# An image tokeniser and a linear-attention block with decay: the products for q and v, the scores and the turn of the outputs change places on TensorE, and the prologue is arranged anew

## The diff under test

- TensorE's order in a step: `make_q` and `make_v` go ahead of the scores and the own sums of the first chunk; `scores(c, 2)` goes between `inter(c, 1)` and `intra(c, 1)`; `turn` and `cumulate` go between `inter(c, 2)` and `intra(c, 2)`. ScalarE and VectorE take their work in an order that fits.
- The cumulated decays move to another bank, behind the scores of the second half of the heads, so other semaphores guard them.
- SyncE issues the loads of the text of group c+3 at the head of step c, before the q blocks' DMAs and the store.
- Prologue: VectorE, and not ScalarE, copies the first turned x; the bias parts are made later on ScalarE; the inner product, the element-wise product and the third layer of image batches 1 to 3, and the inner product and element-wise product of 4 to 7, come later; the statistics of group 1 come last in step -1 on VectorE.

```diff
--- before.py
+++ after.py
@@ -155,7 +155,7 @@
         v_ps = bankV[:, 0:TILES * VD].rearrange("p (t n) -> p t n", t=TILES)
-        cum_ps = bankV[:, TILES * VD:TILES * VD + TILES * H]
+        cum_ps = bankS[:, 1, HB * C:HB * C + TILES * H]
         sc_ps = bankS[:, :, 0:HB * C]
@@ -165,7 +165,7 @@
         gate_ps = [bankS[:, 0, :], bankN[:, 0, :], bankS[:, 0, :]]
-        inner_ps = [bankS[:, 1, :], bankN[:, 1, :], bankS[:, 1, :]]
+        inner_ps = [bankS[:, 1, :], bankN[:, 1, :], bankST[:, 1, :]]
         himg_ps = [bankV, bankST[:, 0, :], bankV]
@@ -261,6 +261,12 @@
                 n = c + 1
+                if 0 <= c and c + 3 < N_GROUPS:
+                    if c >= GROUPS:
+                        sp.wait_ge(s_h2, c - 2)
+                    load_text(c + 3)
+                    if c % GROUPS == 0:
+                        load_image(c + 3)
                 if 0 <= n < N_GROUPS:
@@ -273,12 +279,6 @@
                     store(c - 4)
-                if 0 <= c and c + 3 < N_GROUPS:
-                    if c >= GROUPS:
-                        sp.wait_ge(s_h2, c - 2)
-                    load_text(c + 3)
-                    if c % GROUPS == 0:
-                        load_image(c + 3)
             for r in range(GROUPS):
@@ -320,7 +320,6 @@
             image_gate(2)
-            image_inner(1)
             pe.wait_ge(cst_sem, 16)
@@ -329,13 +328,15 @@
                     pe.wait_ge(s_qfirst, 1)
-                    pe.wait_ge(s_u, 3)
+                    pe.wait_ge(s_mish, 3)
                 if j == 0:
...
                     pe.wait_ge(s_A, T)
+                if j == 0:
+                    pe.wait_ge(s_clip, g + 1)
                 if j == 0 and g > 1:
@@ -415,6 +416,7 @@
                     pe.wait_ge(s_himg, 2)
+                    pe.wait_ge(s_u, 3)
                 for half in (0, 1):
@@ -444,8 +446,6 @@
                 pe.wait_ge(s_oT, g + 1)
-                if g + 2 < N_GROUPS:
-                    pe.wait_ge(s_clip, g + 3)
                 pe.matmul(o_ps, ones_b[:, :], bias_o[:, None, :].broadcast_to([P, TILES, D]), start=True, stop=False,
@@ -463,7 +463,7 @@
                 if g > 0:
-                    pe.wait_ge(s_clip, g)
+                    pe.wait_ge(s_vc, g)
                 if g == 2:
@@ -486,10 +486,10 @@
                 pe.wait_ge(s_before, 3 * g + 3)
-                if g < 2:
-                    pe.wait_ge(s_vc, g + 1)
+                if g == 0:
+                    pe.wait_ge(s_u, 1)
                 else:
-                    pe.wait_ge(s_oT, g - 1)
+                    pe.wait_ge(s_A, TILES * g)
                 for half in (0, 1):
@@ -513,39 +513,42 @@
                     inter(c, 0)
-                    scores(c, 1)
-                    intra(c, 0)
                 if new:
...
                 if c == -1:
-                    image_inner(2)
+                    image_inner(1)
                 if cur:
-                    scores(c, 2)
+                    scores(c, 1)
+                    intra(c, 0)
                     add_state(c, 1)
                     inter(c, 1)
+                    scores(c, 2)
                     intra(c, 1)
...
                     make_k(n)
-                if old:
-                    turn(m)
                 if cur:
...
                     inter(c, 2)
-                    intra(c, 2)
+                if old:
+                    turn(m)
                 if new:
...
                 if c == -1:
-                    image_h(1)
+                    pe.wait_ge(s_parts, 2)
+                    image_inner(2)
+                if cur:
+                    intra(c, 2)
                 if new:
...
                 if c == 0:
-                    pe.wait_ge(s_clip, 2)
+                    pe.wait_ge(s_vc, 2)
                     image_h(2)
...
                     scores(n, 0)
+                    image_h(1)
                 if ahead:
@@ -576,7 +579,6 @@
             act.wait_ge(s_const, 1)
-            output_bias()
 
@@ -591,19 +593,20 @@
                     ins.then_inc(s_osq, 1)
-                if cur:
-                    relu_scores(c, 1)
                 if new:
...
                     act.activation(ez[r][:, :, :], v_ps[:, :, D:VD], ACT.Exp, scale=-1.0).then_inc(s_ez, 1)
+                if cur:
+                    relu_scores(c, 1)
+                if new:
                     act.activation(vs[r][:, :, :], v_ps[:, :, 0:D], ACT.Copy).then_inc(s_vc, 1)
+                    act.wait_ge(s_lam, 2 * n + 2)
+                    act.activation(L[r][:, :, :], er[r][:, :, :], ACT.Ln, scale=0.1, bias=base[:, 0:1]).then_inc(s_L, 1)
                 if cur:
...
                 if new:
-                    act.wait_ge(s_lam, 2 * n + 2)
-                    act.activation(L[r][:, :, :], er[r][:, :, :], ACT.Ln, scale=0.1, bias=base[:, 0:1]).then_inc(s_L, 1)
                     act.wait_ge(s_kps, n + 1)
@@ -621,9 +624,11 @@
                     relu_scores(n, 0)
-                if ahead:
+                if ahead and a > 0:
                     act.wait_ge(s_xTps, a + 1)
                     act.activation(xT[ar][:, :], xqk_ps, ACT.Copy, bias=1.0).then_inc(s_xT, 1)
+                if c == -1:
+                    output_bias()
                 if new and c >= 0:
@@ -758,23 +763,23 @@
                     dve.reciprocal(er[r][:, :, :], eu[r][:, :, :]).then_inc(s_lam, 1)
-                if ahead and not cur:
+                if c == -2:
                     ahead_statistics(a)
-                if c == -2:
                     fold_weights()
...
                     constants()
+                    dve.wait_ge(s_xTps, 1)
+                    dve.tensor_scalar(xT[0][:, :], xqk_ps, 1.0, None, ALU.add).then_inc(s_xT, 1)
+                if c == -1:
                     image_u(1)
-                if c == -1:
-                    image_u(2)
-                if cur:
-                    copy_state(c, 1)
                 if scaled:
...
                     ins.then_inc(s_t, 1)
+                if cur:
+                    copy_state(c, 1)
                 if new:
@@ -786,17 +791,19 @@
                                           ALU.add).then_inc(s_before, 1)
+                if cur:
+                    copy_state(c, 2)
+                if new:
                     dve.wait_ge(s_ke, n + 1)
                     dve.scalar_tensor_tensor(k[r][:, :], ek[r][:, :], 1.0, xqk_ps, ALU.min, ALU.max).then_inc(s_k, 1)
-                if cur:
-                    copy_state(c, 2)
-                if new:
                     dve.wait_ge(s_cum, n + 1)
...
                                       ALU.max, ALU.min).then_inc(s_clip, 1)
-                if c in (-1, 0):
-                    p0, np_ = IMAGE[c + 2]
-                    image_out(c + 2, himg[:, p0:p0 + np_, :])
+                if c == -1:
+                    image_u(2)
+                if c == 0:
+                    p0, np_ = IMAGE[2]
+                    image_out(2, himg[:, p0:p0 + np_, :])
                 if cur:
@@ -809,6 +816,10 @@
                                       vp[r][:, :, :, E:W1E].broadcast_to([P, TILES, H, E]), ALU.mult).then_inc(s_vp, 1)
+                if c == -1:
+                    p0, np_ = IMAGE[1]
+                    image_out(1, himg[:, p0:p0 + np_, :])
+                    ahead_statistics(a)
 
```

More of the change, by code:

```diff
@@ L788, in _ @@
                                           ALU.add).then_inc(s_before, 1)
-                    dve.wait_ge(s_ke, n + 1)
-                    dve.scalar_tensor_tensor(k[r][:, :], ek[r][:, :], 1.0, xqk_ps, ALU.min, ALU.max).then_inc(s_k, 1)
                 if cur:
@@ L793, in _ @@
                 if new:
+                    dve.wait_ge(s_ke, n + 1)
+                    dve.scalar_tensor_tensor(k[r][:, :], ek[r][:, :], 1.0, xqk_ps, ALU.min, ALU.max).then_inc(s_k, 1)
                     dve.wait_ge(s_cum, n + 1)
```

## What the kernel has to compute

```python
x_gate = g * jnp.tanh(jax.nn.softplus(g))            # g = first noisy layer
x = (x_gate * x_inner) @ W3_w.T + W3_b               # then the position code is added
...
q, k, v = jnp.split(x @ qkv_w.T + qkv_b, 3, axis=-1)
q = (jax.nn.elu(q) + 1.0) / math.sqrt(E)
k = jax.nn.elu(k) + 1.0
lambdas = 0.9 + 0.1 * jax.nn.sigmoid(x @ decay_w.T + decay_b)
log_lambda_cum = jnp.clip(jnp.cumsum(jnp.log(lambdas)[..., None], axis=1), -50.0, 50.0)
k_decayed = k * jnp.exp(-log_lambda_cum)
q_decayed = q * jnp.exp(log_lambda_cum)
memory_state = jnp.cumsum(jnp.einsum('blhe,blhf->blhef', k_decayed, v), axis=1)
k_sum_decayed = jnp.cumsum(k_decayed, axis=1)
num = jnp.einsum('blhe,blhef->blhf', q_decayed, memory_state)
den = jnp.einsum('blhe,blhe->blh', q_decayed, k_sum_decayed)[..., None] + 1e-06
out = (num / den).reshape(Bsz, Lsz, D) @ out_w.T + out_b
out = out * jax.lax.rsqrt(jnp.mean(out * out, axis=-1, keepdims=True) + EPS_NORM) * norm_scale
```

## Where the time went without the edit

| what | before |
|---|---|
| median of 3 runs | 296.37 us (294.49 to 298.35) |
| the profiled execution's own time | 295.97 us |
| its span in the trace | 294.1 us |
| busy: PE, PEld, DVE, ACT, POOL | 249.7, 189.7, 188.5, 168.3, 173.1 us |
| PE's busy share by fortieths of the span | 3777989999999999898999999999999998989500 |
| granted clock of PE, in tenths, by fortieths | 9999999999999999999999999999999999999955 |
| mean of one: GpSimd's powers, L836, 24 of them | 852 ns |
| mean of one: GpSimd's normalisation, L841, 72 of them, three a group | 472 ns |

### Profiler output for the unedited kernel

How to read it: one execution, slowest core, us unless ns; L and a number is a source line. 1 busy time by engine, 2 the same in 40 slices (tenths; PEclk the granted TensorE clock), 3 DMA queues, 4 the chain that set the end, 5 groups by cost and what they waited for, 6 DMA issues and landing times.

```text
span 294.1 us, 13797 instructions
## 1 busy us (share of the span) xinstructions
PE 249.7 (85%) x5750; PEld 189.7 (64%) x5750; DVE 188.5 (64%) x841; ACT 168.3 (57%) x467; POOL 173.1 (59%) x326
## 2 busy tenths in 40 slices
PE   3777989999999999898999999999999998989500
PEld 1534667777767777676776777777777776767400
DVE  2546555678767765775686676767676756756540
ACT  3153636676576656656667666766676566566500
POOL 6033312546946854955866597569657648655785
PEclk9999999999999999999999999999999999999955
DMA  5800011011212302202312221122123023012112
GB/s 162 220 0 19 22 38 57 31 30 57 67 40 62 85 23 64 79 29 62 85 43 63 65 84 42 54 78 72 40 56 84 30 56 85 30 43 72 30 27 54
DMA packets 26306, 17.20 MB, mean 58 GB/s; under 512 B 3458, under 2 KB 25602, under 8 KB 26244
## 3 DMA queue, kind: packets, MB, share of 16 engines
q1 hardware_dynamic: 26244, 16.32, 19.9%
HBM read 6.47 MB, written 4.72 MB: 38 GB/s over the span
## 4 chain that ended last, share of the span: by engine, by line
PE 54%; SPq 14%; DMA 9%; DVE 7%; ACT 6%; issue 4%; POOL 4%; POOLq 0%; DVEq 0%
PE bankVS L345 10%; PE bankN L402 9%; SPq L272 7%; PE bankX L480 5%; DMA h<-in_txt 5%; PE bankX L484 5%; PE bankVS L452 4%; PE bankVS L472 3%; ACT A L583 3%; SPq L253 3%; DMA h<-himg 3%; PE bankVS L438 3%; PE bankX L506 3%; SPq L240 2%; DVE stat L687 2%
## 5 line engine op out<-in xcount | busy, mean ns | idle before, releaser
L833 POOL TENSOR_TENSOR rr<-ms,minus_half 128x3 f32<-128x3 f32 x24 | 21.1, 880 | 72.2 <-DVE ms L748 72.2
L345 PE MATMUL bankVS<-qbd,k 64*64 64x256 f32 x576 | 48.1, 401 | 9.0 <-ACT A L583 6.3
L687 DVE BATCH_NORM_STATS2 stat<-h 128x6 f32<-128x128 f32 x144 | 32.3, 279 | 34.6 <-DMA h<-in_txt 22.7
L402 PEld LDWEIGHTS bankN<-vp,A 64*64 64x64 f32 x2304 | 43.4, 134 | 14.1 <-issue 11.9
L402 PE MATMUL bankN<-vp,A 64*64 64x17 f32 x2304 | 46.7, 207 | 6.5
L583 ACT ACTIVATE A<-bankVS 128x512 f32<-128x512 f32 x72 | 43.0, 597 | 14.1 <-PE bankVS L350 10.9
L836 POOL TENSOR_TENSOR rn<-ve,minus_half 128x3 f32<-128x3 f32 x24 | 20.5, 852 | 29.9 <-DVE ve L695 29.9
L841 POOL TENSOR_SCALAR xn<-h,rn 128x128 f32<-128x128 f32 x72 | 33.2, 472 | 2.5
L857 POOL TENSOR_SCALAR y<-h,sc,rn 128x128 f32<-128x128 f32 x72 | 33.2, 474 | 2.4
L345 PEld LDWEIGHTS bankVS<-qbd,k 64*64 64x64 f32 x576 | 15.6, 131 | 19.6 <-ACT A L583 9.5
L846 POOL TENSOR_TENSOR h<-h,tt 128x384 f32<-128x384 f32 x24 | 24.1, 1005 | 6.4 <-DVE tt L775 6.4
(11 more groups left out here) (115 smaller groups left out, 544.4 us busy)
## 6 DMA issues: line engine op xcount, KB each, us to landing
result<-y SPq DMA_DIRECT2D x48, 96.0 KB, 2.4
qbd<-q SPq DMA_DIRECT2D x92, 48.0 KB, 1.9
h<-in_txt SPq DMA_DIRECT2D x32, 96.0 KB, 3.1
h<-in_txt SPq DMA_DIRECT2D x16, 64.0 KB, 2.6
pix<-in_patches SPq DMA_DIRECT2D x1, 512.0 KB, 6.5
h<-himg SPq DMA_DIRECT2D x7, 64.0 KB, 2.7
pix<-in_patches SPq DMA_DIRECT2D x1, 384.0 KB, 4.7
wts<-in_weights SPq DMA_DIRECT2D x1, 324.0 KB, 4.7
```

The lines of the kernel that those rows point to most:

```text
L345: pe.matmul(sc_ps[C * half:C * half + C, hh, :], k[r][ch, x0:x0 + C], qbd[r][ch, :, x0:x0 + C], start=True, stop=False, skip_group_check=True)
L402: mm = pe.matmul(nd_ps[rows_of(half, hh), half, c0:c0 + W1E], A[j][tok, hh, h4, :], vp[r][tok, j, HB * hh + h4, :], start=False, stop=(h4 ...
L687: ins = dve.bn_stats(stat[:, j, :], src[:, j, :])
```

## Forecast, written ahead of the run

The prediction took TensorE to bound the repeated steps. Steps gaining about 16 us and a prologue losing about 2 gave 296.4 - 16 + 2 = 282; it forecast 282.5 us, between 276 and 291.

## Measured

The kernel now needs 6.5% less time.

| what | before | after |
|---|---|---|
| median | 295.43 us (293.7 to 298.35, 4 runs) | 276.27 us (274.14 to 276.37, 4 runs) |
| ratio after to before | | 0.9353, 95% interval 0.9275 to 0.943 |
| span of the profiled execution | 294.1 us | 274.4 us |
| busy PE, PEld, DVE, ACT, POOL, us | 249.7, 189.7, 188.5, 168.3, 173.1 | 240.9, 187.0, 187.6, 164.4, 172.6 |
| PE's idle time, span less busy | 44.4 us | 33.5 us |

The account below looks back on a forecast made before the run.

Parts of the forecast that it names:

- TensorE bounds the steps: In the repeated step of three chunks TensorE is the bound, busy 85% of the span, with 10.04 us per step.
- The waits for loads hardly reach TensorE; I count nothing: Earlier text loads remove VectorE's waits for them in the steps, which hardly reach TensorE; no gain counted.
- The waits of the own sums for TensorE's own completion: Own sums right behind state sums wait 0.25 us, 48 times; scores or turn between take back the 11.9 us.
- The new wait: Second chunk's state sums follow the first's own sums with only the state update between: 0.2 us a step, 5 us.
- q and v over ScalarE's copy of the scores: Before the second scores, 1.6 us of products cover ScalarE's copy; nearly all of 9.5 us (23 waits, 0.41 each) returns.
- The prologue: First q product about 2.5 us sooner, but second turned x near 32 us instead of 30.04: net loss about 2 us.
- The way to the other side: Rival: in shorter steps VectorE's last chain and the q blocks' DMAs bind; 297 us; no chance of its own given.

## Review

### Why the prediction was right in direction and too small

The main cause of the measured gain, 295.4 to 276.3 us, is that TensorE's order in a step no longer leaves it standing: the products were not made faster, but a step of three chunks went from 10.37 to 9.18 us in the mean, 21 times, 24.9 us. About 20.6 us of that is each step's own length, 10.12 us before and 9.14 us after where nothing else disturbs it; about 4.3 us is longer steps that are gone. The prologue took 5.05 us back.

**TensorE bounds the steps: only partly right.** Most steps (13 of 21) before took 10.03 to 10.22 us, set by TensorE. But 8 of 21 took 10.5 to 11.1 us, set by a loop: q, the issues of four DMAs for the q blocks (3.4 us), the store's (1.4 us), the load's, its landing 3.7 us later, VectorE's statistics of the loaded rows, which stand ahead of the next q in VectorE's order. The prediction took the steps to be bound by TensorE from one step of 10.04 us and did not see their spread.

**"The waits for loads hardly reach TensorE; I count nothing": the step that failed.** In the kernel before, the loads issued first alone gave a ratio of 0.9914, about 3 us. In the changed kernel they are worth far more: put back last they raise the time from 276.3 to 287.1 us. A loop of 9.2 to 11.1 us is mostly hidden under a TensorE step of 10.1 us and is not under one of 9.1 us. So the earlier loads are a condition of the gain.

**The waits of the own sums for TensorE's own completion: right mechanism, too small.** In the kernel before, a chunk's own sums stood right behind the state's sums, whose end they wait for. The forecast priced this at 0.25 us twice a step. With the third scores, the turn and the cumulation taken back out of these places the kernel took 293.1 us, and a step 0.75 us more; with the turn and the cumulation alone taken out, 283.3 us and 0.35 us. The idle time in front of the weight load (0.25 us) undercounts the loss: from the state's sums to the own sums the matmuls started 0.43 to 0.48 us apart, and to the scores or the turn that now follow them 0.12 to 0.17 us, so each wait costs about 0.3 us, 0.6 us of the 0.75. The Trainium skill ("TensorE: Matmul & The Clock Gate", section Step-by-step: what each phase is for) has the drain of one matmul hidden under the next one, so that only an isolated one pays it; these distances agree. Some 0.05 us of the 0.75 belong to the experiment, which put the k product right behind the scores. The last 0.1 us is put down to products that overlap in the new order, which is argued and not shown by a run.

**The new wait: right, a little over-sized.** The second state sums behind the first own sums were put at 0.2 us a step. They start 0.30 us behind the state update, and 0.17 us where q and v separate them from the own sums: 0.13 us.

**q and v over ScalarE's copy of the scores: right, with a second effect that was missed.** The forecast took back the 0.4 us a step that the second scores waited for ScalarE. That wait is gone (0.2 us in the whole run). With q and v put back behind the scores the kernel took 292.1 us, 0.80 us more a step. Only 0.35 us of that lies around the wait for ScalarE; 0.58 us is a wait for the cumulated decays, and the new wait is 0.13 us smaller. The decays hang on a chain from the q and v products through ScalarE and VectorE that takes about 5.0 us in that run (the q product at 137.73 us, the cumulation at 142.69 us), and the change had moved the cumulation ahead. That starting q and v first is what pays for that move follows from this chain; the cumulation was not moved back alone.

**The prologue: right sign, under-sized by half.** Forecast was a net loss of 2 us, measured 5.05 us at the third q product (3.0 us in the run with the loads last, whose work before the steps is the same). The first q product came 3.14 us earlier (18.98 against 22.12 us), where 2.5 was forecast. But the second group's statistics, last in VectorE's order, made TensorE wait 4.48 us for the turned x, and after these 4.4 us without work its granted clock was 0.51 for 6.6 us, which the forecast did not have. The turned x came at 33.46 us and not near 32; about 1.5 us of that is an earlier stretch at 1.2 GHz, from 19.4 to 22.9 us, which only two of the five kernels with this prologue had, and where it was missing the turned x came at 32.05 to 32.32 us, as forecast. With these statistics back ahead of the image work the kernel took 270.1 us, the best of all; the wait was gone, the clock stayed at 1.00, and the stretch from the second to the third q product took 10.46 us instead of 12.78. The Trainium skill ("TensorE: Matmul & The Clock Gate", section What's actually happening) has the clock fall to 1.2 GHz when TensorE was idle and return to 2.4 GHz with work; the trace agrees, with 0.51 behind the wait and 1.00 from 40 us on.

**The way to the other side** was that VectorE's last chain of a step would bind once the steps were shorter. It did not: the opened sums waited for it once, 1.0 us, as often as before. The loop through the q blocks' DMAs, which the same rival named, did bind once the loads were put back behind them: with the loads last the steps took 9.86 us in the mean, not 9.18. With the loads first it did not.

The sum: forecast -16 in the steps and +2 in the prologue, -14 in all; measured -24.9 and +5.1, -19.8. In the steps, undisturbed ones fell from 10.12 us (10.16, 10.04 and 10.15 in turn) to 9.14 us (9.25, 8.91 and 9.26), 0.98 us against the 0.7 forecast (6 us over 21 steps), and the long ones vanished (about 4 us net). The 0.98 us are accounted for: 0.75 us for the two places before the own sums, 0.35 us for ScalarE's copy, less 0.13 us for the new wait, make 0.97. The errors in steps and prologue, 9 us and 3 us, partly cancelled, and the range held the time by 0.3 us; that it held is luck.

What stays open: the move of the cumulated decays to another bank and the new orders of ScalarE and VectorE were not run alone; the sum above leaves next to nothing for them in a step. The lower clock behind the 4.48 us wait stood in all five traces that have the wait and in neither of the two kernels with the old prologue nor in the one without the wait; why the earlier stretch came in only two of the five is not shown. In those two the image products ended earlier, at 16.0 and 15.5 us, and TensorE then stood idle for 1.70 us; in the others it was busy to 17.8 us.

### What to carry to other kernels

Where an in-order engine waits for its own result, put independent work between; price the wait by the distance of the starts with and without work between, not by the idle column. When the bounding engine is made faster, compute every loop that runs beside it (issues, landing, the consumer's place in its queue) against the new step: a loop only just hidden is the next bound. Before work is moved last in a prologue, follow whom it releases; an engine left idle there can pay twice, once in waiting and once at the lower clock.

### What the runs showed of the hardware that was not expected

- After 4.4 us without a matmul the next 6.6 us ran at a granted clock of 0.51, though TensorE was busy for 6.54 of them; with the wait removed the clock was 1.00 throughout. It also fell behind a much shorter pause: idle for 1.70 us, busy for 0.52 and idle for 0.74 us, TensorE ran at 1.2 GHz from about 19.4 to 22.9 us, in two of five kernels.
- One DMA issue of the same form on SyncE's queue took from 0.52 to 1.60 us within one step of the kernel before, so a loop through that queue had rounds of 9.23 to 11.11 us.
- Idle time before a weight load is not always idle time of TensorE. In the kernel before, weight loads that followed the k product showed 0.53 us of "issue" each (23 times, 12.2 us) while the matmuls ran on without a gap.
- Small products of different groups overlap. With the own sums right behind the cumulation, their records interleave in the timeline of the changed kernel:

```profile
145.02 0.21 PE L499 MATMUL bankVS<-before,all_ones 64*64 64x24 f32 x1
145.03 0.14 PEld L403 LDWEIGHTS bankN<-vp,A 64*64 64x64 f32 x2
145.03 0.23 PE L403 MATMUL bankN<-vp,A 64*64 64x17 f32 x1
145.03 0.21 PE L499 MATMUL bankVS<-before,all_ones 64*64 64x24 f32 x1
145.04 0.23 PE L403 MATMUL bankN<-vp,A 64*64 64x17 f32 x1
```
